# Cross-attention by pairs of heads: f32 row and column tiles in place of three-product matmuls

## The edit

Keys, values, queries and probabilities are kept as plain f32, with no high and low part. Scores are made for two heads at once, for one half of the tokens: the two heads lie on rows 0 to 63 and 64 to 127 and go to separate score buffers, as two row tiles. The value product of two heads goes to columns 0 to 63 and 64 to 127 as two column tiles, over all 224 tokens; it becomes a unit PV of the plan. ScalarE evacuates each projection with one copy. The multiplication by the inverse sum moves from GpSimd to VectorE. The bank that the value products had becomes a second one for units, so that they alternate. A score unit waits until both steps of the pair before it are masked; before, the scores of a step waited for the step two before. Context and weights stay split, so the projections keep their three products, and so does the output projection. The router moves from steps 8 and 10 to steps 10 and 14.

```diff
-        kT = [sb(f"kT{k}", [128, NM, J], F32R) for k in "hl"]
-        v = [sb(f"v{k}", [JB, NJ, C], F32R) for k in "hl"]
+        kT = sb("kT", [128, NM, J])
+        v = sb("v", [JB, NJ, C])
-        qz = [sb(f"qz{k}", [128, H2, T], F32R) for k in "hl"]
+        q = sb("q", [128, KC, T])
-        pT = [sb(f"pT{k}", [JB, 2, NJ, T], F32R) for k in "hl"]
+        pT = sb("pT", [JB, 2, 2, NJ, T])
...
-        PLAN = {1: ([], [], [V(1, 0)]), 2: ([], [V(1, 1)], []), 3: ([], [V(1, 2)], [("OUT", 0, 0)]), 4: ([], [("OUT", 1, 0)], []),
-                5: ([], [K(0, 0)], []), 6: ([K(0, 1)], [], [("XT", 0, 0)]), 7: ([], [K(1, 0)], [("XT", 1, 0)]),
-                8: ([K(1, 1)], [("RT", 0, 0)], []), 9: ([], [], [V(0, 0)]), 10: ([], [V(0, 1)], [("PRE", 0, 0)]),
-                11: ([], [V(0, 2)], []), 12: ([], [K(2, 0)], []), 13: ([], [K(2, 1)], []), 14: ([], [K(3, 0)], []), 15: ([], [K(3, 1)], [])}
+        PLAN = {0: ([], [K(3, 1)], []), 1: ([], [PV(3)], [V(1, 0)]), 2: ([], [V(1, 1)], []), 3: ([], [V(1, 2), OUT(0)], []),
+                4: ([], [OUT(1)], []), 5: ([], [PV(0)], []), 6: ([], [XT(0)], []), 7: ([K(0, 0)], [K(0, 1)], [XT(1)]),
+                8: ([], [K(1, 0)], []), 9: ([], [PV(1)], [RT]), 10: ([], [V(0, 0)], []), 11: ([K(1, 1)], [K(2, 0)], []),
+                12: ([], [V(0, 1)], []), 13: ([], [PV(2)], [PRE]), 14: ([], [V(0, 2)], []), 15: ([K(2, 1)], [K(3, 0)], [])}
...
-            def normalise(i, h):                      # GpSimd
-                pool.wait_ge(rec_made, i * NH + h + 1)
-                pool.tensor_tensor(s_sb[:, h % 4, :], s_sb[:, h % 4, :], rec[:, h:h + 1].broadcast_to([R, J]), ALU.mult).then_inc(p_made, 1)
...
-            def inverse_sum(i, h):
+            def normalise(i, h):                      # VectorE
                 dve.wait_ge(e_made, i * NH + h + 1)
                 dve.reciprocal(rec[:, h:h + 1], den[:, h:h + 1]).then_inc(rec_made, 1)
+                dve.wait_ge(rec_made, i * NH + h + 1)
+                dve.tensor_scalar(s_sb[:, h % 4, :], s_sb[:, h % 4, :], rec[:, h:h + 1], None, ALU.mult).then_inc(p_made, 1)
...
-            def lo_of_queries(i, g):
-            def lo_of_unit(i, kind, unit):
-            def lo_of_probs(i, h):
...
             def body(i, kind):                        # VectorE
                 for s in range(NH):
+                    if s in (6, 10, 14):
+                        lo_of_outputs(i, kind, (s - 6) // 4)
...
                     if has_step(kind, s + 2):
                         if s + 2 == NH:
                             mask_of(i + 1)
                             dve.wait_ge(mb_made, i + 2)
-                        dve.wait_ge(s_full, i * NH + s + 3)
+                        masked_ready(*step(i, s + 2))
                     if has_step(kind, s + 1):
-                        inverse_sum(*step(i, s + 1))
+                        normalise(*step(i, s + 1))
                     if has_step(kind, s + 2):
                         masked(*step(i, s + 2))
...
-            def scores(i, h):
-                head, t0 = h // 2, (h % 2) * R
-                if not (isinstance(i, int) and i * NH + h < 2):
-                    pe.wait_ge(s_masked, i * NH + (h - 1))
+            def scores(i, u):
+                m, t0 = u // 2, (u % 2) * R
+                if not (isinstance(i, int) and i * (NH // 2) + u == 0):
+                    pe.wait_ge(s_masked, i * NH + 2 * u)
...
                 for a in range(2):
-                    mm = product(scb[h % 2][0:R, a, 0:HW], lambda x, k: qz[x][:, head, t0:t0 + R],
-                                 lambda y, k: kT[y][:, head // 2, a * (J - HW):a * (J - HW) + HW], 1)
+                    for e in range(2):
+                        rows = slice(64 * e, 64 * e + 64)
+                        j0 = a * (J - HW)
+                        mm = pe.matmul(scb[e][0:R, a, 0:HW], q[rows, m, t0:t0 + R], kT[rows, m, j0:j0 + HW],
+                                       start=True, stop=True, tile_position=(64 * e, 0))
                 mm.then_inc(s_full, 1)
...
-            def values(i, head):
...
-                mm = product(ob[:, e * T:e * T + T], lambda x, k: v[x][:, k, 128 * m:128 * m + 128],
-                             lambda y, k: pT[y][:, e, k, :], NJ)
+            def values(ob, m):
+                for k in range(NJ):
+                    for e in range(2):
+                        c0 = 128 * m + 64 * e
+                        mm = pe.matmul(ob[64 * e:64 * e + 64, 0:T], v[:, k, c0:c0 + 64], pT[:, m % 2, e, k, :], start=k == 0, stop=k == NJ - 1,
+                                       tile_position=(0, 64 * e))
+                return mm
```

More of the change, by code:

```diff
@@ L798, in cross_attention @@
         scb = [psum[:, 0:2], psum[:, 2:4]]
[L799 to L800 removed]
+        ptb = psum[:, 4:6].rearrange("p b c -> p (b c)")
+        gen = [psum[:, 6], psum[:, 7]]
         JH = J // 2
@@ L830, in cross_attention, with projections @@
         ORDER["start"] = START
-        SPLIT = {k: [u for u in us if u[0] in ("K", "V")] for k, us in ORDER.items()}
-        def projections(kind, s, slot):
-            return [u for u in units(kind, s, (slot,)) if u[0] in ("K", "V")]
+        SPLIT = {k: [u for u in us if u[0] == "K"] for k, us in ORDER.items()}
+        def projections(kind, s, slots):
+            return [u for u in units(kind, s, slots) if u[0] in ("K", "V")]
         def number(lists, i, kind, unit):
@@ L843, in number @@
                 return n + at
+            if kind == "last":
+                return n + first + (B - 2) * mid + at
             if kind == "end":
@@ L846, in number, with bank, uses_before, unit_places @@
             return i * mid + (n + first - mid + at)
+        assert len(ORDER["mid"]) % 2 == 0
+        BANK = {(k, u): number(ORDER, 1, k, u) % 2 for k in ORDER for u in ORDER[k]}
+        def bank(kind, unit):
+            return gen[BANK[kind, unit]]
+        def uses_before(i, kind, unit, back=0):
+            if kind != "mid":
+                return (number(ORDER, i, kind, unit) - back) // 2
+            return i * (len(ORDER["mid"]) // 2) + (number(ORDER, 0, kind, unit) - back) // 2
         K0, KW = (0, HW), (HW, J - HW)
-        def unit_places(unit):
+        def unit_places(kind, unit):
@@ L924, in load_queries @@
             def load_queries(i):
-                sp.dma_start(q2[:], flat(one(q2_dram, i), "p k t")).then_inc(q_loaded, 16)
+                sp.dma_start(q2[:], flat(one(q2_dram, i), "p k t")).then_inc(q_madeaded, 16)
             load_context(0)
@@ L1029, in _ @@
             pool.wait_ge(trash_stored, 16 * 15)
-            normalise(0, 0)
             def body(i, kind):
                 for s in range(NH):
[L1034 to L1037, removed]
+                    if s in (4, 5) and kind != "last":
+                        split_context(i + 1, *((0, 1) if s == 4 else (2,)))
                     if kind != "first":
@@ L1061, in mask_of, with masked_ready @@
                 dve.tensor_scalar(mb[:], m8[:], 1.0, FLT_MAX, ALU.subtract, ALU.mult).then_inc(mb_made, 1)
-            def inverse_sum(i, h):
+            def normalise(i, h):
                 dve.wait_ge(e_made, i * NH + h + 1)
                 dve.reciprocal(rec[:, h:h + 1], den[:, h:h + 1]).then_inc(rec_made, 1)
+                dve.wait_ge(rec_made, i * NH + h + 1)
+                dve.tensor_scalar(s_sb[:, h % 4, :], s_sb[:, h % 4, :], rec[:, h:h + 1], None, ALU.mult).then_inc(p_made, 1)
+            def masked_ready(i, h):
+                dve.wait_ge(s_full, i * (NH // 2) + h // 2 + 1)
+                if h % 2 and not (isinstance(i, int) and i * NH + h - 3 <= 0):
+                    dve.wait_ge(pt_full, i * NH + h - 3)
             def masked(i, h):
@@ L1073, in masked, with lo_of_outputs @@
                 dve.tensor_scalar(nmx[:, h:h + 1], mx[:, h:h + 1], -1.0, None, ALU.mult).then_inc(nmx_made, 1)
-            def lo_of_queries(i, g):
[L1076 to L1080, removed]
-            def lo_of_unit(i, kind, unit):
[L1083 to L1086, removed]
-            def lo_of_probs(i, h):
[L1089 to L1097, removed]
+            def lo_of_outputs(i, kind, m):
+                dve.wait_ge(o_hi, i * NM + m + 1)
+                dve.tensor_tensor(oT[1][:, m, :], bank(kind, PV(m))[:, 0:T], oT[0][:, m, :].bitcast(F32), ALU.subtract).then_inc(gen_free[BANK[kind, PV(m)]], 1)
             def residual(i, kind, j):
@@ L1193, in tail @@
                     layernorm(i)
-                elif s == 8:
+                elif s == 10:
                     routing(i, kind, 0)
-                elif s == 10:
+                elif s == 14:
                     routing(i, kind, 1)
[L1199 to L1202, removed]
             mask_of(0)
             dve.wait_ge(mb_made, 1)
-            dve.wait_ge(s_full, 1)
+            masked_ready(0, 0)
             masked(0, 0)
-            dve.wait_ge(s_full, 2)
-            inverse_sum(0, 0)
             masked(0, 1)
+            normalise(0, 0)
             def body(i, kind):
```

(106 more changed lines are left out.)

130 lines of the change are left out of this document (55 added, 75 removed).

## What the kernel has to compute

```python
q = (x @ W_q).reshape(b, n, 8, 64)
k = (context @ W_k).reshape(b, j, 8, 64)          # context: 16 x 750 x 384
v = (context @ W_v).reshape(b, j, 8, 64)
sim = jnp.einsum('bihd,bjhd->bhij', q, k) * 64 ** -0.5
sim = jnp.where(mask[:, None, None, :], sim, -finfo.max)
attn = jax.nn.softmax(sim, axis=-1)
out = jnp.einsum('bhij,bjhd->bihd', attn, v).reshape(b, n, 512) @ W_o + b_o
```

## The kernel as it stood

| what | value |
|---|---|
| median of three runs | 3585.29 us |
| profiled execution | 3582.53 us, span 3580.7 us |
| TensorE busy over the span | 3229.6 us (90%) |
| VectorE, ScalarE, GpSimd busy over the span | 53%, 40%, 30% |
| 1300 to 1580 us (cross-attention): TensorE busy | 265.70 of 280 us, granted clock 0.99 |
| the same stretch: VectorE, ScalarE, GpSimd busy | 191.68, 149.22, 126.72 us |
| 350 to 770 us (self-attention): TensorE busy | 359.24 of 420 us, granted clock 0.92 |
| 1300 to 1580 us: steps done (score maskings) | 55, so 5.09 us a step, 81.5 us a sequence |
| TensorE's waits there | 14.3 us by the name of the releaser, all on VectorE: low parts |

### Its profile

How to read it: one execution, slowest core, us unless ns; L and a number is a source line. 1 busy time by engine, 2 the same in 40 slices (tenths; PEclk the granted TensorE clock), 3 DMA queues, 4 the chain that set the end, 5 groups by cost and what they waited for, 6 DMA issues and landing times. The chain is left out here.

```text
span 3580.7 us, 56411 instructions
## 1 busy us (share of the span) xinstructions
PE 3229.6 (90%) x20620; PEld 2832.9 (79%) x20620; DVE 1905.8 (53%) x4026; ACT 1437.4 (40%) x2441; POOL 1091.5 (30%) x820
## 2 busy tenths in 40 slices
PE   5899899748999999999999984999999999999997
PEld 4577777647999999999999983888788878887886
DVE  6888888834666666666666662333233322332232
ACT  5777777614555555555555541111111111111111
POOL 0000000012444444444444442333334242424243
PEclk9899999869999999999999995999999999999999
DMA  2111111140111111111111002222223131313132
GB/s 90 32 40 48 47 41 41 32 148 16 36 34 36 39 34 34 47 35 34 47 37 34 22 16 66 78 70 68 69 76 93 48 89 59 89 48 89 53 94 56
DMA packets 96194, 193.85 MB, mean 54 GB/s; under 512 B 18656, under 2 KB 28640, under 8 KB 94016
## 3 DMA queue, kind: packets, MB, share of 16 engines
q1 hardware_dynamic: 80912, 160.78, 14.2%
q0 software_dynamic: 15152, 31.26, 4.2%
HBM read 144.19 MB, written 47.82 MB: 54 GB/s over the span
## 5 line engine op out<-in xcount | busy, mean ns | idle before, releaser
L1592 DVE CAST f_hh<-f_hf 128x448 fp32r<-128x448 f32 x256 | 116.5, 455 | 891.4 <-ACT f_hf L1616 858.8
L1024 POOL TENSOR_TENSOR c_s_sb<-c_s_sb,c_rec 112x750 f32<-112x750 f32 x256 | 368.1, 1438 | 716.8 <-DVE c_rec L1065 716.4
L1616 ACT ACTIVATE f_hf<-f_h 128x448 f32<-128x448 f32 x256 | 139.3, 544 | 1016.7 <-PE f_h L1652 993.3
L1539 POOL TENSOR_TENSOR f_w1l<-f_raw,f_w1h 128x512 fp32r<-128x512 f32 x130 | 183.6, 1412 | 827.3 <-DVE f_w1h L1574 827.2
L1668 PE MATMUL f_y<-f_w2h,f_hh 128*128 128x512 f32 x896 | 357.9, 399 | 0.0
L1668 PE MATMUL f_y<-f_w2h,f_hl 128*128 128x512 f32 x896 | 354.2, 395 | 0.0
L1668 PE MATMUL f_y<-f_w2l,f_hh 128*128 128x512 f32 x896 | 352.3, 393 | 0.0
L1266 ACT CAST c_pTh<-c_psum 125x672 fp32r<-125x672 f32 x256 | 184.2, 719 | 286.2 <-PE c_psum L1352 284.2
L1652 PE MATMUL f_h<-f_xTh,f_w1h 128*128 128x448 f32 x1024 | 261.6, 378 | 32.3 <-ACT f_hf L1616 16.8
L1275 ACT ACTIVATE c_s_sb<-c_s_sb,c_nmx 112x750 f32<-112x750 f32 x256 | 236.6, 924 | 114.4 <-DVE c_nmx L1073 111.3
L1652 PEld LDWEIGHTS f_h<-f_xTh,f_w1h 128*128 128x128 f32 x1024 | 187.8, 190 | 91.4 <-issue 28.3
(11 more groups left out here) (257 smaller groups left out, 7245.5 us busy)
## 6 DMA issues: line engine op xcount, KB each, us to landing
f_raw<-in_w SPq DMA_DIRECT2D x132, 512.0 KB, 4.3
c_craw<-in_ctxT SPq DMA_DIRECT2D x16, 1125.0 KB, 5.0
a_x_in<-in_x SPq DMA_DIRECT2D x9, 896.0 KB, 5.8
a_xr<-in_x SPq DMA_DIRECT2D x8, 896.0 KB, 5.9
x_dram<-a_xr SPq DMA_DIRECT2D x8, 896.0 KB, 4.8
q_dram<-a_q SPq DMA_DIRECT2D x32, 224.0 KB, 5.2
c_q<-q_dram SPq DMA_DIRECT2D x16, 448.0 KB, 3.5
c_x<-x_dram SPq DMA_DIRECT2D x16, 448.0 KB, 5.6
```

Source lines behind the costliest of these rows:

```text
L1024: pool.tensor_tensor(s_sb[:, h % 4, :], s_sb[:, h % 4, :], rec[:, h:h + 1].broadcast_to([R, J]), ALU.mult).then_inc(p_made, 1)
L1539: pool.tensor_tensor(w1s[1][:, n % NSLOT].rearrange("p k c -> p (k c)"), raw1[:, g % 2, n % 2, :], w1s[0][:, n % NSLOT].rearrange("p k c - ...
L1592: dve.tensor_copy(hs[0][:, l % 2, c * HC:c * HC + HC], hf[:, c, :]).then_inc(h_hi, 1)
L1616: act.activation(hf[:, c, :], H[:, 0:HC], ACT.Gelu_apprx_tanh).then_inc(free, 1)
```

## Measured

New time over old: 0.975, so faster.

The changed kernel takes 3495.34 us (median of four runs, 3494.17 to 3496.62) against 3585.18 us (the kernel before, median of its four runs): 90 us less, a ratio of 0.975 with a 95% interval of 0.9733 to 0.9767. The time lies in the forecast range, 20 us above the forecast value. Its parts did not come as forecast.

A forecast was written before the change was run, and what follows sets the result against it. The prediction took TensorE to bound the cross-attention: 13.3 us a sequence off scores and values, less some 10 us of waits and a possible clock fall, left 7 saved, 16 times, 110 us: 3475 us, range 3405 to 3540.

The forecast's parts named there:

- The tiles overlap: Cross-attention scores and values: two tiles of 64 run at once, 1.28 us a score pair, 2.28 us two heads' values.
- The gain has to come from scores and values: Cross-attention: projections and transposes keep their work, so shorter scores and values give up to 13.3 us a sequence.
- About 10 us a sequence of waits, by layernorm, router and mask: Cross-attention: TensorE waits 2 to 4 us wherever VectorE also has one of these, some 10 us a sequence.
- loop of masking, exponential and scores: Cross-attention, a pair of steps: scores, normalisations, maskings, exponential and small operations take 7.0 us, against 6.6 to 9.4 of TensorE.
- 62 us of TensorE work: Cross-attention: TensorE's work in the pairs of steps, 6.6 to 9.4 us each, comes to 62 us a sequence.
- The clock: TensorE in the cross-attention: its clock may fall from 0.99, as in the self-attention with its waits (0.92).
- The total: Whole kernel: a sequence goes from 81.5 to about 74.5 us, 7 saved 16 times, 110 us.
- the strongest way to a longer time: Tiles of 64 do not overlap: 6 us more a sequence, kernel about 3680 us; chance of slower by over 0.2%: 0.07.

## Afterwards

### Why the prediction was right in its range and wrong in its parts

**Main cause.** The change gained 90 us (3585.2 to 3495.3 us), 59 of them in 14 sequences of the cross-attention and 28 at its start. The sequences became shorter because it cut two things at once that bound the kernel almost equally: TensorE's score and value products (by 11.4 us a sequence) and VectorE's low parts, which stood between one TensorE unit and the next. Neither alone is worth what both are. In the kernel before, cutting TensorE's products alone by 10.9 us a sequence gave 18 us, as TensorE was then idle for 9.5 instead of 4.1 us a sequence, waiting for low parts, and its granted clock fell from 0.99 to 0.96; making the low parts on a few columns alone gave 51 us; both together gave 137 us. The other way round, with TensorE's time put back into the changed kernel (some score and value products made twice) it took 3643.2 us, 1.7% more than the kernel before the change. A sequence of the changed kernel is still 5.0 us longer than with the two cuts alone (78.6 and 73.6 us): TensorE is idle for 7.5 us of it and not for 5.2, at a clock of 0.95 and not of 1.00. Two parts of its new order that cost this are priced below, at about 25 and 37 us for the whole kernel, one at a time.

**The tiles overlap: right, with a small term missing.** The prediction put the scores of a pair of steps at 1.28 us and the values of two heads at 2.28 us, from the four tiles of the self-attention. They took 1.45 and 2.42 us. Made 1.5 times as long, a score unit took 2.08 us: 0.63 us for each further pair of tiles over 376 columns, or 1.7 ns a column, the forecast rate; what was missing is a fixed part of 0.15 to 0.2 us for each such unit. So 11.4 us a sequence and not 13.3. The tiles' overlap agrees with the Trainium skill, TensorEngine Tiling (Array Packing), Key Properties, which has tiles work independently; the same section says that a change of the tiling mode drains the engine, and the fixed part here fits that, though no run shows a drain as such.

**"The gain has to come from scores and values": this step failed.** The prediction took the cross-attention to be bound by TensorE alone. It read "TensorE busy for 265.70 of 280 us" as TensorE alone setting the pace, and gave the removed low parts no price. A busy share of 95% does not tell how close the next limit is: with TensorE's products alone cut by 10.9 us a sequence, the sequence became 1.0 us shorter. The sum also lacked the start of the stage, where 28 us were gained: there a projection followed the one before after 2.98 us, of which 1.15 us was a wait for its low part in the single bank, and after the change, with two banks and no low part, after 1.54 us. The first scores also started behind two projections and no longer behind eleven. How the 28 us split between the second bank, the missing low parts, this order and the shorter products was not tried; some 12 of them are waits that are gone.

**"About 10 us a sequence of waits, by layernorm, router and mask": near in size, right in place for the layernorm alone, and wrong in part of the cause.** The prediction expected TensorE to wait 2 to 4 us wherever VectorE also has one of these. It is idle for 7.5 us a sequence, not 10. Some 6.6 us of it are three waits of 1.96, 2.27 and 2.38 us in steps 5 to 7, around the layernorm; behind the router stands one of 0.5 us, and at the mask none. Part of it is not order but a collision: VectorE's operation on two numbers took 2.28 us instead of 0.16, since it waited for GpSimd's addition that started 0.09 us before it. With that addition held back by some steps the kernel took 3467.6 us, about 25 us less. With the normalisation put back on GpSimd it took 3455.3 us, 37 us less, and TensorE's wait for the maskings fell from 34.8 to 10.4 us over 14 sequences: by that, VectorE's 0.61 us in each step (forecast: 0.8) lay on the loop of masking, exponential and scores. The prediction had this loop, at 7.0 us a pair of steps, but gave it no wait of its own. The collision itself stayed there, on another operation (3.03 us).

**"62 us of TensorE work": too low.** The prediction's own figures give 77.3 us busy a sequence less 13.3, 64.0 us and not 62. Measured were 78.6 us before and 71.1 us after.

**The clock: the fall was foreseen as possible, without a size.** It fell from 0.99 to 0.95 over the 14 sequences. The fall goes with those waits: from 1467 to 1471 us, behind two waits of 1.96 and 2.27 us, the granted clock is 0.60, a mean of the levels 1.2 and 2.4 GHz that lies nearer to the lower, and from 1480 to 1540 us, with waits of 0.37 and 0.50 us only, 1.00. The sum of the idle time alone does not set it: with both cuts on the kernel before, TensorE was idle for 5.2 us a sequence in waits of at most 1.6 us, and the clock was 1.00; with the normalisation back on GpSimd it was idle for 5.5 us in waits of up to 2.5 us, and the clock was 0.96. By the two clocks some 3 us of the 71.1 are due to the fall (an estimate: 71.1 times 1 - 0.95/0.99). This is most of the reason that TensorE's busy time fell by 7.5 us a sequence and not by 11.4.

**The total.** Forecast: 7 us saved in each of 16 sequences, 110 us. Measured: 4.2 us in each of 14, 59 us where the forecast had 98, and 28 us at the start, where it had 14 for the two other sequences. Two errors of opposite sign, a gain in a sequence put too high and a start put too low, brought the forecast of 3475 us within 20 us of the measured time. That closeness is in part luck. What was stated as the strongest way to a longer time, tiles of 64 that do not overlap, did not occur.

### What to carry to other kernels

When an engine is 95% busy, look at what its few waits are for before pricing a cut of its work: if they all name one other engine's output in a shared buffer, as they did here, that engine may be the next limit, and the gain comes only when both are cut. Price the fill of a stage apart from its steady state, for the first units run one after another and show every wait in full. When work is taken off an engine that others pace, look at when its remaining operations will now start, and beside what.

### What the runs showed of the hardware

- A VectorE operation that reads two SBUF operands, or a scaling from SBUF to SBUF, was held up by a running GpSimd tensor_tensor: 2.28 us for 0.16 (beside an addition of 1024 columns), 3.03 us for 0.15 (beside two instructions), 1.66 us for 0.61. The first two, on two numbers per partition, ended within 0.02 us of GpSimd's instruction. The masking beside it, which reads PSUM and SBUF, kept its 0.93 us. The Trainium skill, GPSIMD Engine Reference, Specifications, says that the two engines share SBUF interfaces and that VectorE instructions with two SBUF inputs or in a two-port mode contend; this agrees. The same hazard was in the kernel before, where making the mask, a scaling from SBUF to SBUF, took 1.3 to 2.3 us in 14 of 16 sequences (1.32 us at 1399.66, beside GpSimd's normalisation from 1399.11 to 1400.56), and 0.54 us in every one of the changed kernel but the first.
- A matmul in plain f32 leaves two records in the trace (the router's 8 stand as x16), a transpose in f32 one. Two tiles of 64 rows or of 64 columns in f32 take 1.7 ns a column together, the rate of the four tiles of 32 in the self-attention.
